# GpSimd waits for each eight rows of the first two batches to land and then gathers four at a time; VectorE makes a quarter of batch 1's inner pairs

## The edit

GpSimd issues eight gathers of batch 0, waits until the last four of them have landed, issues the other eight and waits in the same way, and does so for batch 1 too. It then issues four gathers of batch 2 instead of eight. In each frame the gathers come in fours between the first product of an inner pair group (distance 1) and the other two (distances 2 and 3). For batch 1 the inner pairs of the first four fields are made by VectorE at the end of its multiplies in that frame. The orders of ScalarE's and TensorE's work in a frame, and in the last frame, are changed as well.

```diff
+VECTOR_INNER = (1,)
...
+            def gather_and_wait(b, first, last):
+
+                gather(b, first, last)
+                pool.wait_ge(gathered[b][last // QF - 1], GATHER)
+
-            def inner_pairs(b, pair):
+            def inner_pairs(b, pair, apart):
...
-                at = 0
-                for d in (1, 2, 3):
+                q = 1 if pair == 0 and b in VECTOR_INNER else 0
+                for d in apart:
+                    at = sum(QF - nearer for nearer in range(1, d)) * P
                     n = (QF - d) * P
-                    pool.tensor_tensor(intra[:, pair, :, :, at:at + n], x[:, :, :, 0:n],
-                                       x[:, :, :, d * P:d * P + n], ALU.mult).then_inc(intra_done, 1)
-                    at += n
+                    pool.tensor_tensor(intra[:, pair, :, q:, at:at + n], x[:, :, q:, 0:n],
+                                       x[:, :, q:, d * P:d * P + n], ALU.mult).then_inc(intra_done, 1)
...
             pool.wait_ge(ids_first, 16)
-            gather(0, 0, NF)
+            gather_and_wait(0, 0, NF // 2)
+            gather_and_wait(0, NF // 2, NF)
             pool.wait_ge(ids_loaded, 16)
-            gather(1, 0, NF)
-            gather(2, 0, NF // 2)
+            gather_and_wait(1, 0, NF // 2)
+            gather_and_wait(1, NF // 2, NF)
+            gather(2, 0, QF)
             for b in range(1, NB):
-                inner_pairs(b, 0)
-                gather(b + 1, NF // 2, NF)
-                inner_pairs(b, 1)
-                gather(b + 2, 0, NF // 2)
+                inner_pairs(b, 0, (1,))
+                gather(b + 1, QF, 2 * QF)
+                inner_pairs(b, 0, (2, 3))
+                gather(b + 1, 2 * QF, 3 * QF)
+                inner_pairs(b, 1, (1,))
+                gather(b + 1, 3 * QF, NF)
+                inner_pairs(b, 1, (2, 3))
+                gather(b + 2, 0, QF)
...
+            def inner_pairs_shared(b):
+
+                if b not in VECTOR_INNER:
+                    return
+                dve.wait_ge(copied, tile(b, 0, 1) + 1)
+                dve.wait_ge(contracted, part(b - 1, "i0") + 1)
+                x = xt[:, b % 2, :, 0:QF, :].rearrange("p h i s -> p h (i s)")
+                at = 0
+                for d in (1, 2, 3):
+                    n = (QF - d) * P
+                    dve.tensor_tensor(intra[:, 0, :, 0, at:at + n], x[:, :, 0:n], x[:, :, d * P:d * P + n],
+                                      ALU.mult).then_inc(intra_shared, 1)
+                    at += n
...
                 multiply(b, 5)
+                inner_pairs_shared(b)
+                outer_pieces(b - 1, 2)
                 if b == 0:
                     inner_pairs_first(3)
-                outer_pieces(b - 1, 2)
... ScalarE, each frame
+                copy_tile(b, 3, 1)
                 move_feat(b - 2)
-                copy_tile(b, 3, 1)
-                rectify(b, 0)
                 square(b, 0)
                 square(b, 1)
+                mlp_in(frame, "mlp_a")
                 copy_tile(b + 1, 0, 0)
+                rectify(b, 0)
                 sum_outer(b - 1, 1, 0, OP // 2)
                 sum_outer(b - 1, 1, OP // 2, OP)
-                mlp_in(frame, "mlp_a")
...
                 rectify(b, 1)
+                move_yt(b)
                 rectify(b, 2)
-                move_yt(b)
                 copy_tile(b + 1, 1, 0)
+                copy_tile(b + 1, 1, 1)
+                copy_tile(b + 1, 2, 0)
                 sum_outer(b - 1, 2, 0, OP // 2)
-                copy_tile(b + 1, 1, 1)
+                rectify(b, 3)
                 mlp_in(frame, "mlp_c")
-                rectify(b, 3)
-                copy_tile(b + 1, 2, 0)
... ScalarE, last frame
             sum_outer(LAST - 1, 2, 0, 4)
-            sum_outer(LAST - 1, 2, 4, 8)
             rectify(LAST, 3)
             rectify(LAST, 4)
             move_yt(LAST)
             move_zs(LAST)
+            sum_outer(LAST - 1, 2, 4, 8)
+            move_z0(LAST)
             copy_y_last()
-            move_z0(LAST)
... TensorE, each frame
                 transpose_tile(b, 2, 1)
                 contract(b - 1, "i1")
-                contract(b, "u0")
                 sum_pairs(b - 1, 4)
                 turn_y(b - 1)
+                transpose_tile(b, 3, 0)
                 fold_z0(b - 1)
-                transpose_tile(b, 3, 0)
-                contract(b, "u1")
+                contract(b, "u0")
                 transpose_tile(b, 3, 1)
                 form_feat(b - 2)
+                contract(b, "u1")
+                transpose_tile(b + 1, 0, 0)
                 mlp_in(frame, "mlp_a")
-                transpose_tile(b + 1, 0, 0)
+                mlp_in(frame, "mlp_b")
+                transpose_tile(b + 1, 0, 1)
+                sum_pairs(b, 0)
                 contract(b, "u2")
                 contract(b, "sq")
                 contract(b, "u3")
-                sum_pairs(b, 0)
-                transpose_tile(b + 1, 0, 1)
-                mlp_in(frame, "mlp_b")
                 contract(b, "u4")
                 form_yt(b)
                 transpose_tile(b + 1, 1, 0)
                 transpose_tile(b + 1, 1, 1)
                 transpose_tile(b + 1, 2, 0)
+                sum_pairs(b, 1)
+                mlp_in(frame, "mlp_c")
+                sum_pairs(b, 2)
                 contract(b, "u5")
-                mlp_in(frame, "mlp_c")
-                sum_pairs(b, 1)
                 contract(b, "i0")
-                sum_pairs(b, 2)
                 sum_pairs(b, 3)
```

More of the change, by code:

```diff
@@ L124, in build @@
         intra_done = sem("intra_done")
+        intra_shared = sem("intra_shared")
         contracted = sem("contracted")
@@ L512, in copy_tile @@
                         act.wait_ge(intra_done, INTRA * (b - 2))
+                    if b - 2 in VECTOR_INNER:
+                        act.wait_ge(intra_shared, 3 * (VECTOR_INNER.index(b - 2) + 1))
                 act.activation(xt[:, b % 2, half, q * QF:(q + 1) * QF, :], t_ps[:, tbank(b, q, half), :, :],
@@ L666, in _ @@
             move_zs(LAST - 1)
+            copy_tile(LAST, 3, 0)
             move_feat(LAST - 2)
-            copy_tile(LAST, 3, 0)
+            rectify(LAST, 0)
             copy_tile(LAST, 3, 1)
-            rectify(LAST, 0)
             move_z0(LAST - 1)
-            slice_outer(LAST - 1, 1)
-            mlp_in(LAST, "mlp_a")
             square(LAST, 0)
             square(LAST, 1)
+            slice_outer(LAST - 1, 1)
+            rectify(LAST, 1)
+            mlp_in(LAST, "mlp_a")
             sum_outer(LAST - 1, 1, 0, 4)
             sum_outer(LAST - 1, 1, 4, 8)
-            rectify(LAST, 1)
             sum_outer(LAST - 1, 1, 8, 12)
+            rectify(LAST, 2)
             mlp_in(LAST, "mlp_b")
-            rectify(LAST, 2)
             sum_outer(LAST - 1, 1, 12, 16)
             sum_outer(LAST - 1, 2, 0, 4)
-            sum_outer(LAST - 1, 2, 4, 8)
             rectify(LAST, 3)
@@ L688, in _ @@
             move_zs(LAST)
+            sum_outer(LAST - 1, 2, 4, 8)
+            move_z0(LAST)
             copy_y_last()
-            move_z0(LAST)
             mlp_in(LAST, "mlp_c")
+            move_feat(LAST - 1)
             sum_outer(LAST, 1, 0, 2)
-            move_feat(LAST - 1)
             sum_outer(LAST, 1, 2, 4)
             sum_outer(LAST, 1, 4, 6)
+            sum_outer(LAST, 1, 6, 8)
             tail_move(0, 0)
-            sum_outer(LAST, 1, 6, 8)
             sum_outer(LAST, 1, 8, 10)
@@ L748, in contract @@
                         pe.wait_ge(intra_done, INTRA * (b - 1) + 3 * (pair + 1))
+                    if pair == 0 and b in VECTOR_INNER:
+                        pe.wait_ge(intra_shared, 3 * (VECTOR_INNER.index(b) + 1))
                     src = intra[:, pair, :, :, :].rearrange("p h q n -> p h (q n)")
@@ L923, in _ @@
                 transpose_tile(b + 1, 2, 0)
+                sum_pairs(b, 1)
+                mlp_in(frame, "mlp_c")
+                sum_pairs(b, 2)
                 contract(b, "u5")
-                mlp_in(frame, "mlp_c")
-                sum_pairs(b, 1)
                 contract(b, "i0")
-                sum_pairs(b, 2)
                 sum_pairs(b, 3)
+            transpose_tile(LAST, 2, 1)
             turn_y(LAST - 1)
-            transpose_tile(LAST, 2, 1)
             transpose_tile(LAST, 3, 0)
@@ L941, in _ @@
             contract(LAST, "u2")
+            contract(LAST, "sq")
             sum_pairs(LAST, 0)
-            mlp_in(LAST, "mlp_b")
-            contract(LAST, "sq")
             contract(LAST, "u3")
             contract(LAST, "i0")
+            mlp_in(LAST, "mlp_b")
             contract(LAST, "u4")
+            sum_pairs(LAST, 1)
             contract(LAST, "i1")
             contract(LAST, "u5")
-            sum_pairs(LAST, 1)
             sum_pairs(LAST, 2)
```

## What the kernel has to compute

```python
e = jnp.stack([tbl_0[ids[:, 0]], ..., tbl_15[ids[:, 15]]], axis=1)   # 2048 x 16 x 256
xk = e
for i in range(3):
    z = jnp.einsum('bfe,bge->bfge', e, xk).reshape(B_, 256, 256)
    z = jnp.swapaxes(z, 1, 2)
    z = jnp.einsum('bcl,oc->bol', z, Ws[i]) + bs[i][None, :, None]
    z = jax.nn.relu(z)
    z = jnp.sum(z, axis=-1)                                          # 2048 x 16
    outs.append(z)
    xk = jnp.broadcast_to(z[:, :, None], (B_, 16, 256))
h = jnp.concatenate([concatenate(outs, axis=1), dense_ctx], axis=1)  # 2048 x 64
h = jnp.maximum(h @ W_top1 + b_top1, 0.0)
h = jnp.maximum(h @ W_top2 + b_top2, 0.0)
y = h @ W_top3
```

## The kernel as it stood

| | before |
|---|---|
| median of 3 runs | 577.93 us (577.43 to 579.02) |
| profiled execution, its own time | 578.78 us |
| its span in the trace | 577.0 us |
| VectorE busy | 548.9 us (95%) |
| ScalarE busy | 498.7 us (86%) |
| TensorE matmul busy | 470.4 us (82%) |
| GpSimd busy | 469.5 us (81%) |
| GpSimd, gathers (256) | 244.3 us busy, 954 ns of one |
| GpSimd, inner pairs (90) | 211.8 us busy, 2386 ns of one |
| granted TensorE clock, mean | 0.962 |

### Its profile

One profiled execution on the slowest core, in us unless ns is written; L12 is line 12 of the kernel. 1 busy time (PEld: TensorE's weight loads), 2 busy tenths in 40 slices (PEclk: granted clock), 3 DMA queues, 4 the chain that ended last, 5 costly groups with the idle time before them and its releaser, 6 DMA issues.

```text
span 577.0 us, 10687 instructions
## 1 busy us (share of the span) xinstructions
PE 470.4 (82%) x4000; PEld 194.7 (34%) x4000; DVE 548.9 (95%) x323; ACT 498.7 (86%) x1427; POOL 469.5 (81%) x354
## 2 busy tenths in 40 slices
PE   6679696877869698888979788888888879789977
PEld 5224232332324233332423234232333324233234
DVE  1999999999999999999999999998999999999975
ACT  1245989999999999998998999979989899998666
POOL 6778888888888888888888888888888888889611
PEclk9789999999989999998999999989999899999979
DMA  3443211112221122222111222111222211120000
GB/s 98 119 140 90 74 56 56 55 57 73 74 65 56 55 57 64 74 74 58 57 55 56 71 74 74 56 54 56 57 73 74 65 56 56 56 65 2 1 1 0
DMA packets 14332, 35.41 MB, mean 61 GB/s; under 512 B 5493, under 2 KB 5879, under 8 KB 14266
## 3 DMA queue, kind: packets, MB, share of 16 engines
q0 software_dynamic: 12288, 33.57, 20.1%
q1 hardware_dynamic: 1994, 1.17, 0.8%
HBM read 34.71 MB, written 0.01 MB: 60 GB/s over the span
## 4 chain that ended last, share of the span: by engine, by line
POOL 55%; DVE 21%; issue 14%; PE 5%; ACT 4%; DMA 1%; POOLq 0%; DVEq 0%; ACTq 0%
POOL x_rows L321 29%; POOL intra L334 26%; DVE prod L392 16%; DVE outer L426 3%; ACT outer L576 3%; PE z_ps L765 2%; DVE intra L405 1%; DVE outer L444 1%; PE turn_ps L837 1%; DMA x_rows<-in_tbl,ids_sb 1%; PE t_ps L730 1%; PE t_ps L875 0%; PE zs_ps L780 0%; ACT h L612 0%; ACT outer L566 0%
## 5 line engine op out<-in xcount | busy, mean ns | idle before, releaser
L392 DVE TENSOR_TENSOR prod<-t_ps,xt 128x2048 f32<-128x2048 f32 x190 | 420.6, 2289 | 2.5 <-PE t_ps L730 2.5
L321 POOL DMA_INDIRECT x_rows<-in_tbl,ids_sb x256 | 244.3, 954 | 76.0 <-issue 72.7
L576 ACT ACTIVATE outer<-outer,bias_sb 128x256 f32<-128x256 f32 x487 | 241.2, 512 | 11.7 <-DVE outer L426 11.7
L765 PE MATMUL z_ps<-prod,w_sb 128*32 128x512 f32 x1520 | 193.5, 628 | 40.9 <-DVE prod L392 40.0
L334 POOL TENSOR_TENSOR intra<-xt 128x1536 f32<-128x1536 f32 (+2 forms) x90 | 211.8, 2386 | 1.1 <-ACT xt L513 0.6
L426 DVE TENSOR_TENSOR outer<-y_ps,z_all 128x1536 f32<-128x1536 f32 (+2 forms) x66 | 110.7, 1724 | 8.0 <-ACT outer L566 3.7
L513 ACT ACTIVATE xt<-t_ps 128x512 f32<-128x512 f32 x128 | 77.3, 605 | 31.4 <-PE t_ps L730 30.0
L576 ACT ACTIVATION_READ_ACCUMULATOR outer<-outer,bias_sb 128x1 f32 x487 | 99.6, 205 | 0.0
L730 PE MATMUL t_ps<-ident,x_rows 128*128 128x128 f32 x512 | 78.0, 287 | 25.6 <-DVE prod L392 13.8
L765 PEld LDWEIGHTS z_ps<-prod,w_sb 128*32 128x32 f32 x1520 | 44.3, 113 | 143.8 <-issue 118.5
L730 PEld LDWEIGHTS t_ps<-ident,x_rows 128*128 128x128 f32 x512 | 57.6, 147 | 68.8 <-issue 45.1
(11 more groups left out here) (58 smaller groups left out, 207.3 us busy)
## 6 DMA issues: line engine op xcount, KB each, us to landing
x_rows<-in_tbl,ids_sb POOLq DMA_INDIRECT x256
w_sb<-in_w SPq DMA_DIRECT2D x1, 512.0 KB
feat<-in_dense SPq DMA_DIRECT2D x1, 128.0 KB
w_sb<-in_w SPq DMA_DIRECT2D x1, 128.0 KB
ids_sb<-in_ids SPq DMA_DIRECT2D x1, 120.0 KB, 2.0
ident<-in_identity SPq DMA_DIRECT2D x1, 64.0 KB, 2.2
w_sb<-in_w0t SPq DMA_DIRECT2D x1, 64.0 KB, 2.4
sel_sb<-in_sel SPq DMA_DIRECT2D x1, 48.0 KB, 2.4
```

Source lines behind the costliest of these rows:

```text
L321: pool.indirect_dma_start(out=x_rows[:, par, f, :], out_offset=None, in_=tables[f], in_offset=bass.IndirectOffsetOnAxis(ap=ids_sb[:, NF * ...
L392: dve.tensor_tensor(prod[:, m % PROD_RING, half, :].rearrange("p (f g s) -> p f g s", f=QF, g=QF), t_ps[:, tbank(b, q, half), :, :].unsque ...
L576: act.activation(outer[:, o // OP, o % OP, :], outer[:, o // OP, o % OP, :], ACT.Relu, bias=bias12_sb[:, layer - 1, o:o + 1], accum_out=z_ ...
L765: mm = pe.matmul(z_ps[j * GR:(j + 1) * GR, m % 2, 0:n], w0_sb[:, half, slot, :], src[:, half, j * n:(j + 1) * n], start=(slot == 0 and hal ...
```

## Forecast, written ahead of the run

GpSimd and VectorE were taken to share the bound, both about 3.5 us later after the change. 577.9 + 3.5 - 1.9, with a few tenths for the tail, gave about 579.5; the forecast was 579.6 us, range 576.6 to 582.8.

## Measured

Run time went up by 0.74%.

| | before | after |
|---|---|---|
| median | 577.73 us (10 runs, 577.37 to 579.13) | 582.24 us (10 runs, 581.15 to 583.79) |
| profiled execution, its own time | 578.78 us | 582.02 us |
| its span | 577.0 us | 579.9 us |
| VectorE busy | 548.9 us | 554.3 us |
| GpSimd busy | 469.5 us | 470.6 us |

The ratio of after to before is 1.0074 (95% interval 1.006 to 1.0088): slower by 4 to 5 us. The two profiled executions lie 3.2 us apart, since that of before ran 1 us above its median.

A forecast was written before the change was run, and what follows sets the result against it.

The forecast's parts named there:

- Four waits cost GpSimd about 7 us: GpSimd's waits for landed rows: each costs about 1.6 to 1.9 us, four of them about 7 us.
- The moved quarter gives back 3.5 us, so GpSimd is 3 to 4 us late: Half of a three-product group goes to VectorE, returning 3.5 us; GpSimd 3 to 4 us later for every later inner pair.
- The new order of gathers moves none of the pairs: On GpSimd, no later inner pair moves, since as many gathers as before stand ahead of each completed group.
- Three more products cost VectorE 1.8 us: The quarter moved to VectorE adds three products, 1.8 us, as three took 1.89.
- The late row tile stalls VectorE 1.6 us: Batch 0's third row tile lands 1.8 us later; 1.6 us of this becomes a stall of VectorE.
- The new orders win back 1.9 us in the body and a few tenths in the tail: TensorE, ScalarE: row sums no longer behind the first unit's contraction, 1.9 us; four row sums leave the tail's path.
- The sum: Whole kernel: 577.9 + 3.5 - 1.9, with a few tenths for the tail, about 579.5, slightly slower.

## Afterwards

### Why the prediction was right in direction and too low in size

The forecast was 579.6 us, slightly slower (slower had a chance of 0.46), with a range to 582.8; measured were 582.24 us, ratio 1.0074 (1.006 to 1.0088). That is 0.6 us inside the range, and the way there was not the forecast one in several steps.

**The main cause is the four waits for landed rows, through GpSimd.** With them alone taken out of the changed kernel it took 577.21 us, 5.0 us less and 0.9984 of the kernel before. GpSimd has no idle time to give back in the body of the run, so it ends its first inner pairs at 65.77 us and not at 60.84 and stays as far behind (5.6 us near the end). VectorE's outer products wait for its pairs through the contraction, the sums and the slices: the chain that ended last leaves GpSimd at such a contraction, at 456.90 us. That it is GpSimd's lateness which counts, and not VectorE's losses, shows when GpSimd makes all of batch 1's pairs: VectorE came 5.8 us earlier out of that frame, GpSimd's group ended 3.3 us later, and the kernel took 584.22 us, 2.0 more. About 1.6 us of GpSimd's lateness came by way of VectorE (below). The granted clock fell from 0.962 to 0.938, but the kernel without the waits had 0.938 too. Over six kernels with the new orders the span was 58.4 to 59.5 us more than the time at which GpSimd reached one fixed point of batch 14, while that point moved by 5.8 us.

Step by step:

- *Four waits cost GpSimd about 7 us.* Right: 8.3 us idle less 4 x 0.30, 7.1 us. Each was 2.03 to 2.10 us from the end of a gather to the next; in two of the other kernels one of the four was 3.00 and 3.49 us. The Trainium skill ("DMA: Bandwidth & Descriptors", section "Anatomy of one DMA — SWDGE (gpsimd) path") puts the fixed cost of such a transfer at about 2 us, most of it until the write is confirmed. The trace agrees for the waits of 2.03 to 2.10 us, and not for the two longer ones.
- *The moved quarter gives back 3.5 us, so GpSimd is 3 to 4 us late.* The mechanism was right and the sum too small: 4.9 us at the first pairs, 5.6 near the end. The quarter gave back 3.2 us (the group took 1.86 and 1.96 us and not 7.04). Four of the early gathers took 1.38 to 1.66 us and not 0.95, each where VectorE ran batch 0 products of two SBUF tiles; before, three were longer (1.38, 1.01 and 1.54), which makes 1.2 us more. A gather of 1.52 us beside VectorE's shared products, and at 122 us a wait of 1.0 us for TensorE, came on top, 1.6 us together; the new frames win some of it back.
- *The new order of gathers moves none of the pairs.* Wrong. As many gathers stand ahead of each completed group, but a group now starts earlier and split, and it met a semaphore: with the new orders alone (no waits, all pairs on GpSimd) GpSimd waited 2.45 us for the contraction of batch 0's pairs, which also began 1.2 us later than before, and ended its first group at 63.31 us. Part of the cost of the landing waits disappears in that gap, which is why two of them cost 1.0 us (batch 1's) or 1.3 us (batch 0's) and four 6.35 (584.22 against 577.87 us, with all pairs on GpSimd in both).
- *Three more products cost VectorE 1.8 us.* Wrong: 5.62 us, since one of them took 4.69 us and not 0.95 while GpSimd ran two of its own. With GpSimd at gathers the three took 1.90. Not all of it reached the end, as VectorE otherwise waited: moved behind the outer products they took 3.39 us, VectorE waited 3.3 us more for slices, and the kernel gained 1.1 us of the 2.2 (in its profiled execution one landing wait was also 1.0 us longer, so that the share is not settled). The trace before had the sign of it: a sum of VectorE that takes 0.47 us took 3.70 at 539.42, beside GpSimd's product of the last unit.
- *The late row tile stalls VectorE 1.6 us.* Right, 1.55 us.
- *The new orders win back 1.9 us in the body and a few tenths in the tail.* Wrong in both, in opposite directions. With the orders alone VectorE reached the last frame's layer 1 products 2.0 us later than before (546.41 against 544.44), its waits on slices were 4.7 us where they had been 3.7, and the tail was 3.0 us shorter. By the medians the net was 0.6 us, which is not clear of nothing (577.87 us, 0.9989, interval 0.9978 to 1.0001), and not 1.9 or more. Whether the gathers in fours or the orders of TensorE and ScalarE cost the body its 2.0 us was not tried apart.
- *The sum.* Taking both engines to be about 3.5 us late and then subtracting 1.9 missed on both sides: the lateness was over 5 us and the orders gave back less. The sum of 579.5 us also left out the few tenths of the tail that it named. What was missed came mostly from GpSimd's side.

Moving the quarter pays while the waits stand: GpSimd making all of the pairs took 584.22 us, 2.0 more than with the quarter moved. Without the waits the gain is not shown: 577.21 us with the quarter moved and 577.87 without, with intervals that overlap.

### What to carry to other kernels

Where two engines are balanced, find the one that never idles and put each change on its clock: in this kernel a wait given to it early was paid at the end, unless a gap of its own stood behind it; such a gap hides the first microseconds, so that each half of a cost looks cheap when it is tried alone. Work moved to another engine is priced by what both do at that moment; look in the trace for the longest instance of such an instruction and not only at the mean. When a reordering lets something start earlier, list the semaphores it will meet there first.

### What the runs showed of the hardware

In these traces a VectorE product of two SBUF tiles made no headway beside GpSimd products. Its 0.95 us became 4.69 when it started at 78.84, with two GpSimd products running from 79.10 to 82.70, and 2.45 when it started at 82.05 and GpSimd's ended at 83.68; both ended 0.8 us after GpSimd's. Beside gathers it took 0.95. The kernel before has a third case, GpSimd's two products of the last unit, and two equal sums of VectorE, the first beside them and the second behind them:

```profile
533.69 9.14 POOL L343 TENSOR_TENSOR x_rows<-xt 128x2048 f32<-128x2048 f32 x2
...
539.42 3.70 DVE L444 SCALAR_TENSOR_TENSOR outer<-outer,bias_sb,zeros 128x256 f32<-128x256 f32 x1
...
543.04 0.47 DVE L444 SCALAR_TENSOR_TENSOR outer<-outer,bias_sb,zeros 128x256 f32<-128x256 f32 x1
```

VectorE's multiplies with one operand in PSUM took 2.28 us on average in the changed kernel and 2.29 before, with GpSimd busy for 81% of the span. The Trainium skill ("SBUF — State Buffer", section "Who interferes with whom") says that a VectorE instruction with two SBUF inputs contends with a GpSimd instruction that reads SBUF, and that the one issued first keeps the shared ports for its whole instruction. The trace agrees on the pairs of instructions. It does not agree on who goes first: VectorE's product has the earlier start (78.84 against 79.10, while a gather ran) and was the one held, and it sat through two GpSimd instructions in a row and not one.

The other direction is milder: in the changed kernel a gather that ran against such VectorE products took 1.38 to 1.66 us and not 0.95, in batch 0 and again at 82.86 us (1.52). Not every gather did so: before the change the gathers beside the fourth group of such products (45.67 us) took 0.95. A gather reads its row numbers from an SBUF tile, ids_sb, so the same section of the Trainium skill, which speaks of GpSimd instructions that read SBUF, would cover it; whether the shared ports held the gathers was not tried apart.
